# Gated attention with an FFN behind it: the root as exp and log inside the attention tiles, with the scaling, row statistics and first normalisations there too

## The edit

The root of the variance becomes `Exp(0.5 * Ln(v))` on ACT, with a floor of 2^-63 in place of zero, and one table set with both functions is loaded before the first exponential. Variance and floor move from DVE to POOL. The root of tile t-2, and the scaling, the addition to `x` and the row statistics of tile t-3 now run in slots of attention tile t; the power of tile t-4 does too. So tiles 0 to 4 have their statistics, and tiles 0 and 1 their `y`, before the attention ends, and `y` of tiles 0 and 1 is transposed in chunks 6 and 7 of the last tile. Of the FFN's weights, the cast to the high part goes from DVE to ACT, and the addition of the zeros from POOL to DVE. What is left of tiles 5 to 7 runs in the FFN stage. Functions that only moved (the bodies of `turn_y`, `feed_forward`, `keep_y_hi`, `normalise_y`, `scale_context`, `inverse_deviation2`) are cut where the text before shows them.

```diff
...
@@ -373,6 +376,31 @@
+
+            def turn_y(u, i):
+                pe.wait_ge(y_done, u + 1)
+                if u < 2:
+                    pe.wait_ge(exp_done, LAST - SBANKS + 1 + u)
...
@@ -414,38 +442,18 @@
                             weigh(t, 0, i)
                     if c == 2:
                         value_product(t)
+                    if not has_next(t):
+                        if c == 6:
+                            turn_y(0, 0)
+                        if c == 7:
+                            turn_y(1, 1)
 
             over_tiles(pe, body)
             for i in range(JC):
                 weigh(TILES - 1, 1, i)
 
...
-
             pe.wait_ge(exp_done, LAST)
-            turn_y(0, 0)
-            turn_y(1, 1)
...
@@ -500,10 +508,36 @@
+            def weights_hi(g):
+
+                act.wait_ge(w_deq_done, g + 1)
+                act.copy(w_hi[:, g, :], w_deq[g % 2][:, :]).then_inc(ffn_hi_done, 1)
+
+            def logarithm(u):
+
+                act.wait_ge(floor_done, u + 1)
+                act.activation(tile_of(VAR, u), tile_of(VAR, u), ACT.Ln).then_inc(log_done, 1)
+
             def root(u):
 
-                act.wait_ge(relu_done, u + 1)
-                act.activation(tile_of(VAR, u), tile_of(VAR, u), ACT.Sqrt).then_inc(root_done, 1)
+                act.wait_ge(log_done, u + 1)
+                act.activation(tile_of(VAR, u), tile_of(VAR, u), ACT.Exp, scale=0.5).then_inc(root_done, 1)
+
+
...
@@ -517,6 +551,7 @@
             keep_hi(0, 1)
             act.wait_ge(k_hi_done, 1)
             act.copy(k_hi_swapped[0][C:P, :], k_hi[0][0:C, :].bitcast(F32)).then_inc(swapped[0][0], DMA)
+            act.preload_act_table_set("natural_log_exp_and_others")
             for c in range(AHEAD_E):
                 exponentials(0, c)
 
@@ -540,47 +575,37 @@
                         keep_sums(t - 1, 1)
                     if c == 7 and has_second_next(t):
                         keep_hi(t + 2, 0)
-
-                    if c == 6 and not has_next(t):
-                        root(0)
+                    if not has_second_next(t):
+                        g = (t - TILES + 2) * (GROUPS // 2)
+                        if c == 2:
+                            weights_hi(g)
+                        if c == (7 if has_next(t) else 5):
+                            weights_hi(g + 1)
+                    if t >= 2:
+                        if c == 2:
+                            logarithm(t - 2)
+                        if c == 3:
+                            root(t - 2)
+                    if not has_next(t):
+                        if c == 5:
+                            normalise_y(0)
+                        if c == 6:
+                            normalise_y(1)
 
             over_tiles(act, body)
             keep_turned(TILES - 1, CHUNKS - 1)
-            root(1)
-
-
-            def keep_y_hi(u, i):
-
-                act.wait_ge(y_turned, u + 1)
-                if not (isinstance(u, int) and u < 2):
-                    act.wait_ge(ffn_done, u - 1)
-                act.copy(yt_hi[i][:, :], score_bank[i][:, :]).then_inc(yt_hi_done, 1)
-
-            def normalise_y(u):
-
-                act.wait_ge(shift2_done, u + 1)
-                if u >= 2:
-                    act.wait_ge(y_turned, u - 1)
-                act.activation(y[u % 2][:, :], tile_of(X, u), ACT.Identity, bias=shift2[:, u:u + 1],
-                               scale=rstd2[:, u:u + 1]).then_inc(y_done, 1)
-
-
-            root(2)
-            root(3)
+            keep_y_hi(0, 0)
             keep_sums(TILES - 1, 0)
-            root(4)
-            normalise_y(0)
-            normalise_y(1)
-            keep_y_hi(0, 0)
             keep_y_hi(1, 1)
             normalise_y(2)
+            normalise_y(3)
+            logarithm(TILES - 2)
+            root(TILES - 2)
             keep_sums(TILES - 1, 1)
-            root(5)
-            normalise_y(3)
-            root(6)
             for u in range(2, TILES):
                 keep_y_hi(u, u % 2)
-                if u == 3:
+                if u == 4:
+                    logarithm(TILES - 1)
                     root(TILES - 1)
                 if u + 2 < TILES:
                     normalise_y(u + 2)
...
-            def variance(t):
-
-                dve.wait_ge(mean_squared, t + 1)
-                dve.tensor_tensor(tile_of(VAR, t), tile_of(VAR, t), mean_sq[:, :],
-                                  ALU.subtract).then_inc(var_done, 1)
-
-            def relu(t):
-                dve.wait_ge(var_done, t + 1)
-                dve.tensor_scalar(tile_of(VAR, t), tile_of(VAR, t), 0.0, None, ALU.max).then_inc(relu_done, 1)
 
@@ -710,6 +725,7 @@
             def after_attention(u):
 
                 dve.wait_ge(scaled_done, u + 1)
+                dve.wait_ge(mean_added, u + 1)
                 dve.scalar_tensor_tensor(tile_of(X, u), tile_of(CTX, u), tanh_g[:, 0:1], tile_of(X, u),
                                          ALU.mult, ALU.add).then_inc(x2_done, 1)
 
@@ -735,10 +751,11 @@
                 dve.scalar_tensor_tensor(w_deq[g % 2][:, :], w_int[:, g, :], -QUANT_ZERO, sz[:, g, 0, :],
                                          ALU.add, ALU.mult).then_inc(w_scaled, 1)
 
...
+            def dequantise(g):
+
+                dve.wait_ge(w_scaled, g + 1)
+                dve.tensor_tensor(w_deq[g % 2][:, :], w_deq[g % 2][:, :], sz[:, g, 1, :],
+                                  ALU.add).then_inc(w_deq_done, 1)
 
 
             statistics(0)
@@ -783,10 +800,13 @@
                         if c == 5:
                             with_mean(t - 1)
                             square_mean(t - 1)
-                        if c == 6:
-                            variance(t - 1)
+                    if t >= 3:
+                        if c == 3:
+                            after_attention(t - 3)
+                        if c == 5:
+                            row_statistics(t - 3)
                         if c == 7:
-                            relu(t - 1)
+                            finish_statistics(t - 3)
                     if c == 3:
                         keep_values(t, 0)
                     if c == 4:
@@ -807,26 +827,13 @@
                         if c == 0:
                             scale_weights(g)
                         if c == 1:
-                            weights_hi(g)
+                            dequantise(g)
                         if c == 5 - late:
                             scale_weights(g + 1)
                         if c == 6 - late:
-                            weights_hi(g + 1)
+                            dequantise(g + 1)
 
             over_tiles(dve, body)
-
-            dve.wait_ge(root_done, 1)
-            dve.tensor_tensor(tile_of(CTX, 0), tile_of(CTX, 0), tile_of(VAR, 0), ALU.mult).then_inc(scaled_done, 1)
-            after_attention(0)
-            row_statistics(0)
-            after_attention(1)
-            finish_statistics(0)
-            row_statistics(1)
-            finish_statistics(1)
-            after_attention(2)
-            row_statistics(2)
-            finish_statistics(2)
-
 
...
@@ -841,23 +848,19 @@
                                          tile_of(X, u), ALU.mult, ALU.add).then_inc(result_done, 1)
 
             keep_y_lo(0, 0)
-            after_attention(3)
-            row_statistics(3)
             keep_y_lo(1, 1)
-            finish_statistics(3)
             for u in range(1, TILES):
                 if u > 1:
                     keep_y_lo(u, u % 2)
-                if u + 3 < TILES:
-                    after_attention(u + 3)
-                    row_statistics(u + 3)
+                late = {1: TILES - 3, 2: TILES - 2, 4: TILES - 1}.get(u)
+                if u == 3:
+                    with_mean(TILES - 1)
+                if late is not None:
+                    after_attention(late)
+                    row_statistics(late)
                 add_ffn(u - 1, (u - 1) % 2)
-                if u + 3 < TILES:
-                    finish_statistics(u + 3)
-                if u == 1:
-                    with_mean(TILES - 1)
-                if u == 2:
-                    relu(TILES - 1)
+                if late is not None:
+                    finish_statistics(late)
             add_ffn(TILES - 1, 1)
 
 
...
-            def dequantise(g):
-
-                pool.wait_ge(w_scaled, g + 1)
-                pool.tensor_tensor(w_deq[g % 2][:, :], w_deq[g % 2][:, :], sz[:, g, 1, :],
-                                   ALU.add).then_inc(w_deq_done, 1)
-
...
+            def variance(t):
+
+                pool.wait_ge(mean_squared, t + 1)
+                pool.tensor_tensor(tile_of(VAR, t), tile_of(VAR, t), mean_sq[:, :],
+                                   ALU.subtract).then_inc(var_done, 1)
+
+            def floor_variance(t):
+
+                pool.wait_ge(var_done, t + 1)
+                pool.tensor_scalar(tile_of(VAR, t), tile_of(VAR, t), VAR_FLOOR, None,
```

(144 more changed lines are left out.)

## What the kernel has to compute

```python
h  = layernorm(x)                                  # over the last axis, eps 1e-5
qp = Wq @ instance_norm(h)   + bq                  # 64 x 512 for each batch
kp = Wk @ instance_norm(ctx) + bk
sp = Ws @ ctx + bs
attn    = softmax(qp.T @ kp, axis=-1)              # 512 x 512 for each batch
mean    = attn-weighted sum of sp
mean_sq = attn-weighted sum of sp * sp
std = sqrt(relu(mean_sq - mean * mean))
x = x + tanh(g_xattn) * (instance_norm(ctx) * std + mean)
w = (q - 8) * scales + zeros                       # 512 x 512, groups of 128
x = x + tanh(g_ffn) * (layernorm(x) @ w.T)
```

## The kernel as it stood

| | |
|---|---|
| median of 3 runs | 201.19 us (200.88 to 202.25) |
| the profiled execution, time and span | 201.95 us, span 200.1 us |
| PE busy | 171.7 us (86%), 816 matmuls |
| DVE busy | 157.0 us (78%) |
| ACT busy | 127.1 us (64%) |
| POOL busy | 120.9 us (60%) |
| one 128x512 operation | POOL: normalisation of probabilities 0.88 us (mean of 64), scaling of the context 1.28 us, a subtraction in float32 1.79 us; DVE: 0.43 to 1.06 us; ACT: root 0.63 us, table load 1.28 us |
| chain that ended last | PE 45%, DVE 26%, ACT 12%, issue 7%, DMA 3%, POOL 2% |

### Its profile

How to read it: one execution, slowest core, us unless ns; L and a number is a source line. 1 busy time by engine, 2 the same in 40 slices (tenths; PEclk the granted TensorE clock), 3 DMA queues, 4 the chain that set the end, 5 groups by cost and what they waited for, 6 DMA issues and landing times.

```text
span 200.1 us, 2899 instructions
## 1 busy us (share of the span) xinstructions
PE 171.7 (86%) x816; PEld 106.3 (53%) x816; DVE 157.0 (78%) x337; ACT 127.1 (64%) x271; POOL 120.9 (60%) x143
## 2 busy tenths in 40 slices
PE   0359799999799979997997999799979893999993
PEld 0235556564465545554644565465446442787882
DVE  3868798779778976997699769955978687999751
ACT  2336767947776685959486948676594994563510
POOL 2125578458645754784487458685798957598300
PEclk9999999999999999999999999999999999699999
DMA  6247680773078127804760540073000000011322
GB/s 164 92 102 213 139 233 0 176 217 135 18 166 271 73 66 154 305 5 115 186 227 0 139 126 0 6 179 80 0 2 0 3 0 0 3 52 52 126 87 105
DMA packets 10880, 20.09 MB, mean 100 GB/s; under 512 B 1648, under 2 KB 1776, under 8 KB 10864
## 3 DMA queue, kind: packets, MB, share of 16 engines
q1 hardware_dynamic: 10864, 19.90, 35.3%
HBM read 9.67 MB, written 2.10 MB: 59 GB/s over the span
## 4 chain that ended last, share of the span: by engine, by line
PE 45%; DVE 26%; ACT 12%; issue 7%; DMA 3%; POOL 2%; SPq 2%; ACTq 0%; DVEq 0%
PE pv_bank L361 11%; PE score_bank L337 8%; ACT probs L484 6%; DVE neg_max L669 5%; PE turn_bank L348 5%; PE score_bank L438 4%; PE score_bank L439 4%; DVE VAR L693 4%; PE score_bank L442 4%; PE proj_bank L373 3%; DVE CTX L650 3%; DVE VAR L698 2%; ACT VAR L501 2%; DMA params_sb<-in_params 2%; DVE q_lo L663 2%
## 5 line engine op out<-in xcount | busy, mean ns | idle before, releaser
L886 POOL TENSOR_SCALAR probs<-probs,rden 128x512 f32<-128x512 f32 x64 | 56.4, 882 | 35.0 <-DVE rden L675 34.6
L484 ACT ACTIVATE probs<-score_bank,neg_max 128x512 f32<-128x512 f32 x64 | 44.3, 692 | 33.6 <-DVE neg_max L669 30.8
L361 PE MATMUL pv_bank<-probs_t,values 128*128 128x512 f32 x120 | 60.3, 604 | 0.9 <-ACT VAR L501 0.6
L669 DVE TENSOR_REDUCE neg_max<-score_bank 128x1 f32<-128x512 f32 x64 | 43.5, 681 | 20.3 <-PE score_bank L337 20.2
L348 PEld LDWEIGHTS turn_bank<-ident,probs 128*128 128x128 f32 x256 | 29.7, 142 | 26.7 <-issue 18.0
L348 PE MATMUL turn_bank<-ident,probs 128*128 128x128 f32 x256 | 37.6, 279 | 3.2 <-ACT probs_t L492 2.8
L492 ACT COPY probs_t<-turn_bank 128x512 f32<-128x512 f32 x64 | 37.3, 586 | 0.2
L361 PEld LDWEIGHTS pv_bank<-probs_t,values 128*128 128x128 f32 x120 | 19.7, 190 | 13.0 <-issue 12.5
L337 PE MATMUL score_bank<-k_hi,q_hi 64*128 64x512 f32 x32 | 16.6, 518 | 2.6 <-DVE k_lo_swapped L759 2.5
L337 PE MATMUL score_bank<-k_hi_swapped,q_hi_swapped 64*128 64x512 f32 x32 | 16.6, 518 | 0.0
L438 PE MATMUL score_bank<-w_hi,yt_hi 128*128 128x512 f32 x32 | 14.1, 440 | 0.0
(11 more groups left out here) (106 smaller groups left out, 343.1 us busy)
## 6 DMA issues: line engine op xcount, KB each, us to landing
X<-in_x SPq DMA_DIRECT2D x8, 256.0 KB, 3.1
CTX<-in_context SPq DMA_DIRECT2D x8, 256.0 KB, 3.4
q_hi_swapped<-q_hi SPq DMA_DIRECT2D x16, 128.0 KB, 2.3
q_lo_swapped<-q_lo SPq DMA_DIRECT2D x16, 128.0 KB, 2.4
ctx_now<-in_context SPq DMA_DIRECT2D x8, 256.0 KB, 2.6
sz<-in_scales_zeros SPq DMA_DIRECT2D x4, 512.0 KB, 4.9
out<-result SPq DMA_DIRECT2D x8, 256.0 KB, 2.0
k_hi_swapped<-k_hi SPq DMA_DIRECT2D x15, 128.0 KB, 2.4
```

Source lines behind the costliest of these rows:

```text
L361: mm = pe.matmul(sums_bank(t, b)[:, :], values[:, i, b, :, :].rearrange("p a c -> p (a c)"), probs_t[b][:, i, :], start=(i == 0), stop=(i ...
L484: act.activation(probs[c % SBANKS][:, :], score_bank[c % SBANKS][:, :], ACT.Exp, bias=neg_max[:, c:c + 1], accum_out=den[:, c:c + 1]).then ...
L669: dve.tensor_reduce(neg_max[:, c:c + 1], score_bank[c % SBANKS][:, :], AX_X, ALU.max, negate=True).then_inc(max_done, 1)
L886: pool.tensor_scalar(probs[c % SBANKS][:, :], probs[c % SBANKS][:, :], rden[:, c:c + 1], 1.0, ALU.mult, ALU.mult).then_inc(probs_done, 1)
```

## Forecast, written ahead of the run

It took PE as nearly full in the attention and POOL in the last tiles. 201.2 - 4.5 + 0.5 - 1.5 + 1 + 1 = 197.7 us, with perhaps 0.7 us off on ACT 197.0 us; range 194.8 to 199.8 us.

## Measured

Faster: a run takes 4.9% less time than it did.

The changed kernel takes 191.42 us (median, 191.05 to 192.38) against 201.23 us for the kernel before: ratio 0.951, 95% interval 0.947 to 0.955. The profiled span falls from 200.1 to 189.4 us.

What follows compares the result with a forecast made beforehand.

Steps and rivals of the forecast that it cites:

- crowding in the attention: Attention tiles from the third on: new POOL, ACT and DVE work costs 0.2 us per middle tile, 1 us in all.
- the seam: Between last attention matmul and first FFN matmul: having y and its transposes ready earlier removes the 4.5 us hole.
- moved transposes: Last attention tile: two rounds of transposes, 1.3 us, move in where PE idles 2.3 of 20 us; perhaps 0.5 us come back.
- the clock: First FFN tile: if PE never stops, the clock stays up and the tile takes 3.23 us, not 4.78: 1.5 us less.
- the last tiles: Last two attention tiles: POOL sheds four zero additions yet is 2 to 3 us fuller and feeds PE probabilities: 1 us more.
- The term of 0.7 us: ACT's table load and root ahead of its last copies go, which gives perhaps 0.7 us.
- The rival: Attention: probabilities queue behind POOL work, or log/exp reload tables; six tiles grow 1.4 us each, 203.6 us; slower 0.08.

## Review

### Why the prediction was wrong: the attention tiles got shorter, not longer

The forecast was 197.0 us (194.8 to 199.8), the time is 191.42 us. The direction was right, and the price of one stage, the middle tiles of the attention, was wrong by 6.1 us, more than the range is wide (5 us).

**The step that failed: the change was counted to cost crowding in the attention, 1 us in the middle tiles.** The forecast read from the rows of before that TensorE was nearly full in the middle tiles (18.56 of 20 us) and asked only what the new work on GpSimd and ScalarE would cost. It did not ask what the other 1.4 us waited for. The answer stood in the trace of before: TensorE's projection of the next k waited 1.4 us in each middle tile for VectorE's low part of q (6.8 us in five waits), and VectorE was late because variance (1.68 us) and guard (1.05 us) stood ahead of that in its order. The change took both off VectorE, whose work the forecast put at "a little more": it went from 15.6 us in a middle tile to 14.0 us, and to 15.0 us where the row statistics came in. The middle tiles went from 18.82 to 17.34 us, and to 18.1 us with the row statistics: 5.1 us won in five tiles, where 1 us of loss was counted. Crowding there was, and more than forecast: 0.8 us in each of three tiles, 2.3 us in all. But 1.5 us in each of five tiles, 7.4 us, stood against it and was put at nothing. This is the main cause of the miss, and one of the two halves of the gain. Two runs show it: with variance and guard alone moved to GpSimd the kernel of before took 197.44 us and had its middle tiles at 17.34 us; with these two alone put back on VectorE the changed kernel took 201.11 us, as much as before (ratio 0.997), with tiles of 18.84 and 19.9 us. What is not shown is whether moving the two behind the low part of q, still on VectorE, would have been enough.

**Right: the seam, sized a little low.** The forecast counted 4.5 us for the hole between the last attention matmul and the first FFN matmul, less 0.5 us for the moved transposes. The hole is gone, 5.1 us by the modelled ends. With y of two tiles made late on ScalarE and transposed behind the last attention matmul the changed kernel took 194.67 us, 3.7 us more than as changed (2.4 us between the two profiled executions, whose hole was 3.75 us).

**Right in the traces of before and after, but not shown as a law: the clock.** The forecast counted 1.5 us for the first FFN tile at a granted clock of 0.59. That tile went from 4.78 to 3.54 us, 1.2 us less, at full clock. But in the profiled execution with y made late, 3.75 us of hole, of which 2.33 us fully idle, did not bring the clock down behind it, and with variance back on VectorE and no hole at the seam it fell in the middle of the attention, behind a wait of 1.84 us (0.92 in the tile from 111.5 to 132.9 us, which took 21.4 instead of 19.9 us). Behind two waits of the same length it stayed up. So a closed seam does not by itself keep the clock up, and why it fell where it did is open.

**Near in its sum, not in its working: the last tiles.** The forecast counted 0.5 us for moved transposes and 1 us for a GpSimd some 2 to 3 us fuller; the last two tiles and their end grew by 1.6 us, with GpSimd 6.0 us fuller (30.0 us of 32.8, against 24.1 of 31.2). What kept the loss so small is the split of the weights' work, which the forecast named only as "sheds four additions of zeros": with the split undone the changed kernel took 196.95 us, 5 us more, and GpSimd was 14.37 of 14.49 us busy while TensorE waited for normalised probabilities.

**The term of 0.7 us** for the table load and root ahead of ScalarE's last copies was not measured by itself. **The rival** (GpSimd holds up the probabilities, or log and exp load tables in each tile, 203.6 us) did not happen: log and exp share a loaded set, and TensorE's waits for GpSimd's probabilities came to 1.0 us in all (0.3 us before). Even with the square root function and its two loads of 1.28 us in each of those tiles the kernel took 193.36 us.

The parts do not add up one by one. Against the kernel before, variance and guard alone gave a ratio of 0.982, with the weights' split 0.974, with all 0.951; without variance and guard the rest gave 0.997. Work taken off one engine counts only as far as the next chain, here GpSimd in the last tiles and the y chain at the seam, allows.

### What to carry to other kernels

Before pricing what a change adds to a stage whose main engine is nearly full (here 93% busy), list what the rest waits for and follow that wait back along its engine's program order: work that nobody needs soon (here a variance) can stand ahead of work that everybody waits for (here the low part of q). Then look at every operation that the change takes away, and ask whether it was on that chain. When work moves to a fuller engine, find the stage where that engine is fullest (here GpSimd in the last two tiles) and move something else off it there.

### What the runs showed of the hardware that was not expected

- The same subtraction of 128x512 float32 took 1.68 us on VectorE beside a busy GpSimd, 1.06 us at best, and 1.29 us on GpSimd. So in most tiles the move took more time from VectorE than it gave to GpSimd. The maximum with a constant took 1.05 us on VectorE beside GpSimd and 0.43 us in one place in the last tile before; on GpSimd it took 1.50 us.
- "Perfetto Trace Analysis" of the Trainium skill (section "Optimizing Scalar/DVE Operations") warns that moving work between VectorE and GpSimd might not help, as they share a read port. Here it did: 1.5 us for each middle tile, as the two operations stood in VectorE's order ahead of a result that TensorE waited for.
- A hole of 3.75 us at the seam left the clock at 1.00 in the next 3.2 us, where one of 4.5 us in the kernel before had 0.59 in the next 4.2 us (one profiled execution each).
- With variance and guard back on VectorE the clock fell to 0.50 behind an idle time of 1.84 us, and not behind two others as long.
- A granted clock shown as full does not mean matmuls at full speed at the start: in the changed kernel those over 512 columns took 0.63 us each between 8.3 and 15.9 us, where the page shows 9 tenths or more, and 0.39 to 0.40 us from 18.5 us on.
- The two table loads around a square root took 1.28 us each and started 0.01 to 0.02 us after the instruction ahead of them had ended.
